# Fewer copies of the query rows in the DRAM scratch of a two-layer cross-attention kernel

### What is the reference?

```python
x = x + _L0_xattn_ref(_layernorm(x), fside_BxSxS_0, ctx_1024, ctx_1024, ...)  # keys: 128 of side + 120 of ctx
x = x + _L0_ffn_ref(_layernorm(x), ...)                                       # 8 experts, top 2
x = x + _L1_xattn_ref(_layernorm(x), ctx_1024, ctx_1024, ...)                 # keys: 120 of ctx
x = x + _L1_ffn_ref(_layernorm(x), ...)
# inside an attention, for each of 16 heads:
scores = jnp.einsum('bhqd,bhkd->bhqk', Q, K) / jnp.sqrt(d)                    # d = 8
out = jnp.einsum('bhqk,bhkd->bhqd', softmax(scores), V)
```

### What does the change do?

The scratch of a query pair has five slots in place of three blocks of three. They hold parts 0, 1, 2, 0, 1. Two transfers write them: one of three parts, one of two. The load for a reads the three neighbouring slots a, a+1, a+2, so stack row a + 5*(8*c + d) holds query part (a + c) mod 3, where it held part a; with key part c beside it, the nine products are the same, in another order of rows. The waits that count the writes count two a pair in place of three.

```diff
+Q_SLOTS = 2 * NPART - 1
+Q_WRITES = 2
...
-    q_scr = nc.dram_tensor(tag + "q_rows", (2, 2, NPART, NPART, DH, H, 2, S), BF16, kind="Internal").ap()
+    q_scr = nc.dram_tensor(tag + "q_rows", (2, 2, Q_SLOTS, DH, H, 2, S), BF16, kind="Internal").ap()
...
                 def write_q(pr):
-                    for k in range(NPART):
-                        sp.dma_start(q_scr[p, pr, :, k].rearrange("a d h b s -> (d h) a (b s)"),
-                                     q_parts[:, :, 2 * pr:2 * pr + 2].rearrange("r a b s -> r a (b s)")).then_inc(q_written[pr], 16)
+                    for slot0, n in ((0, NPART), (NPART, Q_SLOTS - NPART)):
+                        sp.dma_start(q_scr[p, pr, slot0:slot0 + n].rearrange("a d h b s -> (d h) a (b s)"),
+                                     q_parts[:, 0:n, 2 * pr:2 * pr + 2].rearrange("r a b s -> r a (b s)")).then_inc(q_written[pr], 16)
...
                 def load_q(pr):
-                    wait_apart(sp, q_written[pr], (g2.n + 1) * 16 * NPART, passed)
+                    wait_apart(sp, q_written[pr], (g2.n + 1) * 16 * Q_WRITES, passed)
                     for a in range(NPART):
                         sp.dma_start(q_st[p][a:TERM_TOP:ROW_STEP, pr].rearrange("r h b s -> r (h b s)"),
-                                     q_scr[p, pr, a].rearrange("c d h b s -> (c d) (h b s)")).then_inc(st_loaded[p][pr], 16)
+                                     q_scr[p, pr, a:a + NPART].rearrange("c d h b s -> (c d) (h b s)")).then_inc(st_loaded[p][pr], 16)
...
                     for pr in range(2):
-                        wait(act, q_written[pr], gj.n * 16 * NPART)
+                        wait(act, q_written[pr], gj.n * 16 * Q_WRITES)
```

### What did one profiled run look like?

The page is one execution under the profiler, slowest core; times in us unless marked ns, Lnnn a source line. Parts: engine busy times, 40 slices in busy tenths (PEclk is TensorE's granted clock), DMA queues, the critical chain, the costliest instruction groups (busy, mean ns, idle before and its releaser), DMA issues. The chain is left out here.

```text
span 1565.3 us, 46512 instructions
## 1 busy us (share of the span) xinstructions
PE 1343.3 (86%) x16805; PEld 1104.8 (71%) x16805; DVE 1093.0 (70%) x3395; ACT 871.8 (56%) x1634; POOL 870.1 (56%) x1021
## 2 busy tenths in 40 slices
PE   1799999898999989369999999359999999979998
PEld 0477777777777777269999999237777777757676
DVE  6779877787888886525544454447888888667775
ACT  1377666666676657245555565116666666634444
POOL 5457678788778865646666666334455544022221
PEclk9899999999999999679999999659999999979999
DMA  6677766666666650422222222488988897312121
GB/s 181 203 201 228 215 202 198 190 193 187 198 206 199 183 169 31 175 54 58 63 60 59 61 60 62 105 222 245 255 249 237 259 262 214 113 48 77 64 84 45
DMA packets 183990, 239.30 MB, mean 153 GB/s; under 512 B 37744, under 2 KB 147184, under 8 KB 176608
## 3 DMA queue, kind: packets, MB, share of 16 engines
q1 hardware_dynamic: 164608, 209.51, 44.1%
q0 software_dynamic: 13024, 25.91, 6.8%
q10 hardware_dynamic: 6144, 1.06, 0.4%
HBM read 148.34 MB, written 87.00 MB: 150 GB/s over the span
## 5 line engine op out<-in xcount | busy, mean ns | idle before, releaser
L708 DVE TENSOR_REDUCE L_neg_max<-L_ps_mx 128x2 f32<-128x496 f32 (+1 forms) x768 | 492.9, 659 | 153.9 <-PE L_ps_mx L865 151.6
L587 ACT ACTIVATE L_p<-L_ps_sc 120x512 f32<-120x512 f32 (+1 forms) x768 | 418.4, 599 | 217.5 <-PE L_ps_sc L852 209.5
L865 PE MATMUL L_ps_mx<-stack_k,stack_q 118*128 118x248 bf16 (+1 forms) x2048 | 301.6, 251 | 44.3 <-DMA stack_q<-L_q_rows 26.3
L852 PE MATMUL L_ps_sc<-stack_q,stack_k 122*120 122x128 bf16 (+1 forms) x3072 | 300.3, 222 | 14.1 <-DMA stack_q<-L_mT 13.7
L852 PEld LDWEIGHTS L_ps_sc<-stack_q,stack_k 122*120 122x120 bf16 (+1 forms) x3072 | 239.9, 123 | 77.5 <-issue 35.3
L885 PE MATMUL L_ps_o<-L_p,L_v 120*9 120x128 f32 (+1 forms) x6144 | 222.8, 278 | 4.3 <-ACT L_o_sb L614 3.8
L865 PEld LDWEIGHTS L_ps_mx<-stack_k,stack_q 118*128 118x128 bf16 x2048 | 148.5, 100 | 93.7 <-DVE L_neg_max L708 35.3
L885 PEld LDWEIGHTS L_ps_o<-L_p,L_v 120*9 120x9 f32 (+1 forms) x6144 | 145.3, 91 | 42.8 <-issue 25.7
L1440 DVE TENSOR_TENSOR M_hT<-M_act_a,M_ps_g 128x384 f32<-128x384 f32 x135 | 74.8, 554 | 131.4 <-ACT M_act_a L1414 93.9
L1231 POOL DMA_INDIRECT routed_in<-R_xn,R_slot x128 | 127.3, 994 | 39.7 <-issue 32.3
L1363 POOL DMA_INDIRECT routed_out<-M_y,M_x x135 | 132.0, 978 | 28.7 <-issue 19.4
(11 more groups left out here) (193 smaller groups left out, 2327.5 us busy)
## 6 DMA issues: line engine op xcount, KB each, us to landing
L_q_rows<-L_q_parts_sb SPq DMA_DIRECT2D x192, 192.0 KB, 3.9
stack_q<-L_q_rows SPq DMA_DIRECT2D x192, 192.0 KB
stack_k<-L_k_rows SPq DMA_DIRECT2D x96, 372.0 KB
stack_k<-L_k_rows SPq DMA_DIRECT2D x96, 180.0 KB
L_k_rows<-L_k_parts_sb SPq DMA_DIRECT2D x32, 372.0 KB
M_x<-routed_in SPq DMA_DIRECT2D x135, 66.0 KB
x<-L_out SPq DMA_DIRECT2D x32, 256.0 KB
L_x<-routed_out POOLq DMA_DIRECT2D x32, 256.0 KB
```

The source lines that it names most:

```text
L587: nc.scalar.activation(p_t[t][u % 2][:, quarter * 4 * S:(quarter + 1) * 4 * S], ps_sc[n % NSC][0:KEYS[t], :], ACT.Exp).then_inc(sc_read, 1)
L708: nc.vector.tensor_reduce(neg_max[:, b, kk * HPB:(kk + 1) * HPB], v, AX.X, ALU.max, negate=True).then_inc(max_read, 1)
L852: last = mm(ps_sc[n % NSC][0:KEYS[t], j * S:(j + 1) * S], k_st[p][:, b // 2, h, b % 2, k0:k0 + KEYS[t]], q_st[p][:, b // 2, h, b % 2], sta ...
L865: last = mm(ps_mx[i % NMX][:, j * NK:(j + 1) * NK], q_st[p][0:TERM_TOP, b // 2, h, b % 2], k_st[p][0:TERM_TOP, b // 2, h, b % 2], start=Tr ...
```

### What were the times without the change?

| what | value |
|---|---|
| median of 3 runs | 1579.2 us (1573.93 to 1579.21) |
| profiled execution, its own time | 1567.03 us |
| profiled execution, span | 1565.3 us |
| PE / DVE / ACT / POOL busy | 86% / 70% / 56% / 56% |
| DMA moved | 239.30 MB, 153 GB/s mean |
| granted TensorE clock, mean | 0.946 |

### Did it help?

Slower: a run takes 0.62% more time than it did.

The changed kernel takes 1583.36 us (median of 19 runs, 1574.93 to 1591.57), the kernel before 1573.52 us (median of 19 runs, 1565.27 to 1582.52). The ratio is 1.0062, with a 95% interval of 1.004 to 1.0084: it became slower by some 10 us, where 11 us less had been forecast. The two profiled executions span 1565.3 and 1579.3 us.

The account below looks back on a forecast made before the run. The prediction took TensorE, not the transfers, to set the pace in the steady stretches, hiding nearly all saved traffic. Gains of 5 us (fills), 3 us (maxima) and 3 us (normalised rows) took 1579.2 to 1568 us, range 1557 to 1579.

Parts of the forecast that it names:

- The 31.8 us that TensorE waits for GpSimd's normalised rows: Layer 0: these waits, partly for scatters that share the transfer engines, were to shrink by about a tenth, 3 us.
- The sum: Whole kernel: gains of 5, 3 and 3 us on the path that sets the end, 11 us off 1579.2 us.
- The rival of the prediction: Loads reading the same slots crowd the maxima's small transfers; their 13.7 us double, about 1590 us; slower by over 0.5%: 0.07.
- The fills of the two layers: Start-up of both layers: five TensorE waits for query-row loads each shorten by about 1 us, 5 us in all.
- its waits for the transfers of the maxima: Scores waiting for small transfers, 13.7 us: with less traffic queued ahead in layer 1, a quarter less, 3 us.

### Why was the prediction wrong?

The main cause is a collision of transfers in layer 0. The forecast was 11 us less; measured were 10 us more (1583.4 against 1573.5 us; the forecast started from 1579.2 us, a median of three runs). The changed kernel issues the three key loads of a group of layer 0, 1116 KB, 3.2 us after the first of GpSimd's four scatters (small indirect DMAs that send normalised rows to the experts), where the kernel before issued them after 4.4 us (means of eleven groups). The scatters land later, GpSimd starts the rows that wait for them 9.5 us after the first scatter in place of 8.8, and TensorE's wait for these rows grows from 31.8 to 39.7 us. With nothing changed but that these loads are held until the scatters have landed, the kernel went from 1583 to 1545 us, and TensorE's wait to 19.1 us. With the old layout and the old bytes kept, and the key loads issued ahead of the second pair's writes, the kernel before went from 1573 to 1594 us. The packets of the scatters show it too: the last packet of the four ended 7.8 us after the first scatter was issued in the kernel before, 8.4 in the changed one, 6.2 with the loads held and 9.1 in the kernel before with its loads issued earlier (means of eleven groups, worked out from each packet's start and length).

The steps of the prediction, one by one:

- *The 31.8 us that TensorE waits for GpSimd's normalised rows shrink by a tenth, 3 us, as the scatters share the DMA engines with less traffic.* This is the step that failed, in its sign: the wait grew by 7.9 us, to 39.7. The forecast took the mean load of the DMA engines as what matters to a scatter. What mattered was what else is in flight from the first of the four scatters until they have landed, some 7 to 9 us. The writes were a pause: while they kept SyncE busy, for 4.4 us a group in the mean of eleven, it could not issue the loads; with fewer writes the pause is 3.0 us. Fewer writes alone do help the scatters: with the loads held in both kernels, the scatters have landed 6.8 us after the first of them in place of 8.1, the rows start 7.7 us after it in place of 8.3, and the wait is 19.1 us in place of 27.9. Without the hold the earlier loads take back more than that, 9.5 us in place of 8.8.
- *The sum had no term for TensorE's clock.* The longer waits cost more than their length. In the steady groups of layer 0 the same matmuls were busy 442.8 us in place of 432.9, at a granted clock of 0.94 in place of 0.97: 58 us of the stretch at 1.2 GHz against 31 us, from the records of the granted clock. The four transposes that follow each of the eleven waits show it: they took more than 1.0 us, at 1.2 GHz, in 9 of 11 groups of the changed kernel and in 3 of 11 before, and 0.63 to 0.67 us, at 2.4 GHz, in the others; with the loads held it was 0 of 11, and 2 of 11 when that kernel ran once more. The length of a single wait does not settle it: one of 1.7 us was followed by the lower clock and one of 3.8 us was not. So the 18.4 us that these groups lost are 9.9 us of slower work and 8.5 us of idleness. The kernels with the shortest waits, 19.1 us, spent 24 and 27 us of the stretch at 1.2 GHz, the one with the longest, 48.5 us, spent 72 us. Below the waits of the kernel before little more came back: with the loads held in the changed kernel, TensorE was idle 12.0 us less in these groups than in the kernel before, and busy only 0.9 us less (9.1 and 3.0 us when it ran once more).
- *The rival of the prediction: loads that read the same slots and start earlier crowd the small transfers of the maxima, 1590 us.* It had the right first half, loads that start earlier, and the wrong victim. The wait for the maxima fell from 13.7 to 11.5 us; those crowded were the scatters. That three loads read the same slots costs nothing that can be seen: with the overlapping loads kept and the writes of layer 0 made as long as before, the kernel took 1564 us, and layer 0's attention 675.3 us, against 675.8 of the kernel before.
- *The fills of the two layers, where TensorE waits for loads of query rows, give 5 us, and its waits for the transfers of the maxima 3 us.* These went the right way, with less than was forecast: 3.0 and 2.2 us. The waits for query rows fell from 26.3 to 23.3 us, those for the maxima from 13.7 to 11.5. In layer 1, where nothing is scattered, attention took 382.6 us in place of 389.8, and in its steady part TensorE is busy the same 248 us and idle 8.6 us in place of 13.9. The three profiles with the old writes in layer 1 have 386 to 390 us for that stage, the four with the new ones 380 to 383.

The Trainium skill, in "DMA: Bandwidth & Descriptors" under "Issuing engines are not separate DMA queues", says that transfers started by ScalarE, SyncE or GpSimd end up on the same 16 DMA engines and interleave there. By that rule the scatters of GpSimd are not shielded from the loads of SyncE, and the runs agree: moving SyncE's loads alone moved the landing of GpSimd's scatters, and with them the start of the rows, from 7.7 us after the first scatter to 9.5.

What stays open: in what order the DMA engines take the packets of loads, writes and scatters. A packet of the scatters took 172 to 184 ns in the mean in all seven profiles, so they were hardly moved more slowly, and mainly came to their turn later. The stage times rest on one profile of each kernel, and on two of the changed kernel with the loads held, which agree within 0.8 us in the steady groups.

### What carries over to other kernels?

A transfer that is taken away also ends the time in which its queue issues nothing else: ask what comes next in that queue, when it will now start, and which small transfer with someone waiting for it is in flight at that moment. If the freed time lands a large load on such a transfer, hold the load by a wait for the small one where it has slack; here that turned 10 us lost into some 25 us won. The hold is worth this only together with the fewer writes: in the kernel before it won nothing (1572.8 against 1571.4 us). A share of busy DMA engines over 100 us says nothing of this; the issue times of one group, side by side in both kernels, do.

### What did the runs show of the hardware beyond what was expected?

- 18.4 us of lost time in 13 groups came from 8.5 us of added idleness of TensorE and 9.9 us of slower matmuls: here waits that grew by 0.7 us each, in an engine busy for over 90% of the stretch, cost about double by way of the granted clock. In the kernel before with its loads issued earlier it was 17.8 us of idleness and 12.8 us of slower work. With the loads held in the changed kernel, 12.0 and 9.1 us less idleness than in the kernel before brought back only 0.9 and 3.0 us of TensorE's work (two profiles).
- The six writes of the kernel before, 1152 KB, held SyncE's queue for 4.93 us in the group shown, and four writes with 640 KB for 2.85 us; in the mean of eleven groups 4.4 and 3.0 us.
- GpSimd's scatters of 128 rows are sensitive to both kinds of traffic: the rows behind them started 7.7 us after the first scatter with the fewer writes and the loads held, 8.3 us with the old writes and the loads held, 9.5 us with the fewer writes and the loads 3.2 us after the first scatter.
